# Attention and feed-forward on one core: six exponential slots instead of four, and tile 7 turned one step later

**Profile.** How to read it: one execution, slowest core, us unless ns; L and a number is a source line. 1 busy time by engine, 2 the same in 40 slices (tenths; PEclk the granted TensorE clock), 3 DMA queues, 4 the chain that set the end, 5 groups by cost and what they waited for, 6 DMA issues and landing times.

```text
span 1125.3 us, 21967 instructions
## 1 busy us (share of the span) xinstructions
PE 1042.6 (93%) x7411; PEld 675.1 (60%) x7411; DVE 931.2 (83%) x1588; ACT 740.5 (66%) x1666; POOL 564.9 (50%) x902
## 2 busy tenths in 40 slices
PE   7899999999999999999999999999999999997653
PEld 5566666666666666666666666666666666654442
DVE  5988888888888888888888888888888888888397
ACT  5777666676677666766677666766666667665354
POOL 5355565555555665555555655555556655542200
PEclk9999999999999999999999999999999999999887
DMA  5355556655455555554455565544555565545311
GB/s 157 80 114 123 132 122 137 141 119 120 110 119 125 128 129 141 131 116 116 111 125 129 123 141 137 119 116 115 119 126 128 132 142 126 120 111 125 84 38 37
DMA packets 74193, 134.05 MB, mean 119 GB/s; under 512 B 26849, under 2 KB 36833, under 8 KB 74081
## 3 DMA queue, kind: packets, MB, share of 16 engines
q1 hardware_dynamic: 73504, 132.26, 50.3%
q10 hardware_dynamic: 576, 0.39, 0.1%
HBM read 21.17 MB, written 2.36 MB: 21 GB/s over the span
## 4 chain that ended last, share of the span: by engine, by line
PE 62%; DVE 19%; issue 11%; ACT 4%; POOL 1%; SPq 1%; DMA 1%; DVEq 0%; ACTq 0%; POOLq 0%
PE ps_s L775 26%; PE ps_x L829 22%; DVE tile L600 7%; DVE stage L609 7%; PE ps_x L788 6%; PE ps_x L840 4%; PE ps_x L711 2%; ACT pt L506 2%; ACT full L467 1%; DVE stats L624 1%; POOL tile L363 1%; SPq L315 1%; ACT tile L459 1%; DVE recips_sb L619 1%; DVE pt L646 1%
## 5 line engine op out<-in xcount | busy, mean ns | idle before, releaser
L600 DVE TENSOR_SCALAR_CACHE_REDUCE tile<-ps_s 128x1024 f32<-128x1024 f32 x512 | 606.7, 1221 | 153.2 <-PE ps_s L775 149.7
L459 ACT ACTIVATE tile<-tile,neg_max 128x640 f32<-128x640 f32 (+7 forms) x512 | 397.2, 777 | 211.8 <-POOL tile L363 211.7
L775 PE MATMUL ps_s<-ks,qs 64*128 64x512 f32 x3072 | 424.7, 408 | 11.0 <-DVE tile L600 7.7
L363 POOL TENSOR_SCALAR_AFFINE_SELECT tile<-tile 128x128 f32<-128x128 f32 x512 | 149.9, 293 | 454.3 <-DVE tile L600 453.4
L775 PEld LDWEIGHTS ps_s<-ks,qs 64*128 64x128 f32 x3072 | 269.4, 184 | 131.0 <-issue 49.4
L829 PE MATMUL ps_x<-pt,vs 128*64 128x256 f32 (+1 forms) x2560 | 270.4, 362 | 0.1
L609 DVE STREAM_TRANSPOSE stage<-tile 128x640 f32<-128x640 f32 (+3 forms) x256 | 253.5, 1019 | 0.1
L829 PEld LDWEIGHTS ps_x<-pt,vs 128*64 128x64 f32 x2560 | 173.6, 137 | 108.4 <-issue 34.9
L788 PE MATMUL ps_x<-ident,tile 128*128 128x128 f32 x640 | 117.8, 290 | 13.6 <-ACT full L467 11.9
L788 PEld LDWEIGHTS ps_x<-ident,tile 128*128 128x128 f32 x640 | 69.3, 140 | 96.8 <-issue 43.5
L711 PE MATMUL ps_x<-xs,ws 128*128 128x512 f32 x381 | 119.2, 422 | 0.3 <-DVE xs L575 0.3
(11 more groups left out here) (75 smaller groups left out, 559.4 us busy)
## 6 DMA issues: line engine op xcount, KB each, us to landing
pt<-stage SPq DMA_DIRECT2D x512, 120.0 KB, 3.3
pt<-stage SPq DMA_DIRECT2D x512, 88.0 KB, 2.1
rb<-recips SPq DMA_DIRECT2D x64, 256.0 KB, 4.1
out<-y SPq DMA_DIRECT2D x4, 512.0 KB, 3.2
y<-in_L_attn_x SPq DMA_DIRECT2D x3, 512.0 KB, 8.2
pt<-in_L_attn_Wkv SPq DMA_DIRECT2D x2, 384.0 KB, 6.4
pt<-in_L_attn_x SPq DMA_DIRECT2D x2, 256.0 KB, 4.3
wos<-in_L_attn_Wo SPq DMA_DIRECT2D x1, 512.0 KB, 7.2
```

The lines of the kernel that those rows point to most:

```text
L363: pool.affine_select(out=block_of, in_=block_of, compare_op=ALU.is_ge, fill=fill, base=0, pattern=[[-1, P]], channel_multiplier=1).then_in ...
L459: act.activation(cols, cols, ACT.Exp, bias=neg_max[:, at:at + 1], scale=-1.0, accum_out=sums[:, p % 2, a, t:t + 1]).then_inc(s_exp, 1)
L600: dve.tensor_scalar(tile[:, at, :], ps_s[scores_at(p, t, a)][:, :], -SCALE, None, ALU.mult, ALU.min, accum_out=neg_max[:, at:at + 1]).then ...
L775: ins = mm(ps_s[scores_at(p, t, a)][:, c * HALF:(c + 1) * HALF], qs[rows, p % 2, qh, t * P:(t + 1) * P], ks[rows, p % 2, kh, c * HALF:(c + ...
```

**Old kernel.**

| | before |
|---|---|
| median of 3 runs | 1128.13 us |
| profiled execution | 1127.08 us, span 1125.3 us |
| TensorE matmul busy | 1042.6 us (93%) |
| VectorE busy | 931.2 us (83%) |
| ScalarE busy | 740.5 us (66%) |
| GpSimd busy | 564.9 us (50%) |
| L600 evacuations, VectorE | 606.7 us, 512 of 1221 ns |
| L609 turns, VectorE | 253.5 us, 256 of 1019 ns |
| L459 exponentials, ScalarE | 397.2 us, 512 of 777 ns |
| L315 moves, to landing | 3.3 us (120 KB), 2.1 us (88 KB) |

**Task.**

```python
# x: (4, 1024, 128); 16 heads of 64; Wq (128, 1024), Wkv (128, 2048), Wo (1024, 128); FFN weights 128 x 128
def attn(x, Wq, Wkv, Wo, bo):
    q, k, v = heads(x @ Wq), heads((x @ Wkv)[..., :1024]), heads((x @ Wkv)[..., 1024:])
    s = einsum('bhid,bhjd->bhij', q * 64 ** -0.5, k)
    gm = max(s, axis=-1, keepdims=True)                 # over all columns, masked ones too
    p = where(triu(ones((N, N), bool), 1), 0.0, exp(s - gm))
    out = einsum('bhij,bhjd->bhid', p, v) / (sum(p, axis=-1, keepdims=True) + 1e-8)
    return merge(out) @ Wo + bo

def ffn(x, W_r, W_k, W_v, mu_r, mu_k):
    x_prev = concatenate([zeros((B, 1, C)), x[:, :-1]], axis=1)
    r = sigmoid((mu_r * x + (1 - mu_r) * x_prev) @ W_r)
    k = (mu_k * x + (1 - mu_k) * x_prev) @ W_k
    return r * (square(relu(k)) @ W_v)

x = layernorm(x + attn(x, ...))
x = layernorm(x + ffn(x, ...))
```

**Change tried.**

`tile` has six slots (three steps of two heads) instead of four, so an evacuation waits for the turn of the tile three steps back. VectorE turns tile 7 of the pair before after both evacuations of step 1 (head 0) and between the evacuations of step 2 (head 1); before, this was after the evacuations of step 0 and between those of step 1. For the last pair, the turn of head 1 now comes behind the first batch's first normalization. The values' buffer `vs` shrinks from 16 to 12 key tiles: the first four tiles keep two places in turn, the last four have one, and ScalarE's copy into these waits for the last product of the pair just before.

```diff
@@ -19,7 +19,7 @@
 SCALE = DH ** -0.5
 EPS_SUM = 1e-8
 EPS_LN = 1e-5
-RING = 4
+RING = 6
 XSLOTS = 2
 MASKED = 3.0e38
 
@@ -62,6 +62,11 @@
 
 def slot_of(p, t, a):
     return 2 * ((TILES * p + t) % (RING // 2)) + a
+
+
+def v_place(i, j):
+
+    return i % 2 * 4 + j if j < 4 else 4 + j
 
 
 def scores_at(p, t, a):
@@ -134,7 +139,7 @@
         wos = sb("wos", [P, PAIRS, C])
         qs = sb("qs", [P, 2, 2, N], F32R)
         ks = sb("ks", [P, 2, 2, N], F32R)
-        vs = sb("vs", [P, 2, TILES, 2, P])
+        vs = sb("vs", [P, 12, 2, P])
         tile = sb("tile", [P, RING, N])
         neg_max = sb("neg_max", [P, RING])
         sums = sb("sums", [P, 2, 2, TILES])
@@ -469,8 +474,9 @@
             def take_v(i, n):
                 act.wait_ge(s_vproj, 4 * i + n + 1)
 
-                at_least(act, s_pv[2], 2 * (i - 1))
-                act.activation(vs[:, i % 2, 2 * n:2 * n + 2, :, :],
+                at_least(act, s_pv[2], 2 * (i - 1) if n < 2 else 2 * i)
+                at = v_place(i, 2 * n)
+                act.activation(vs[:, at:at + 2, :, :],
                                ps_x[BANK["v", i, n]][:, :].rearrange("p (t e c) -> p t e c", t=2, e=2), ACT.Copy
                                ).then_inc(s_vs, 1)
 
@@ -590,7 +596,7 @@
 
             def evacuate(p, t, a):
 
-                q, u = (p, t - 2) if t >= 2 else (p - 1, t + TILES - 2)
+                q, u = (p, t - 3) if t >= 3 else (p - 1, t + TILES - 3)
                 if u in BLOCKWISE:
                     at_least(dve, s_turned, 8 * q + 2 * (u - 4) + a + 1)
                 else:
@@ -650,7 +656,7 @@
                 for t in range(TILES):
                     if p < ALL_PAIRS:
                         evacuate(p, t, 0)
-                    if t == 1 and p > 0:
+                    if t == 2 and p > 0:
                         turn_tile(p - 1, TILES - 1, 1)
                     if p < ALL_PAIRS:
                         evacuate(p, t, 1)
@@ -659,11 +665,11 @@
                     if t == X_AT and p < ALL_PAIRS:
                         for b, c in x_half(p):
                             low_of_tokens(b, c)
-                    q, u = (p, t - 1) if t > 0 else (p - 1, TILES - 1)
-                    if 0 <= q < ALL_PAIRS and u in BLOCKWISE:
-                        turn_tile(q, u, 0)
-                        if u < TILES - 1:
-                            turn_tile(q, u, 1)
+                    if t == 1 and p > 0:
+                        turn_tile(p - 1, TILES - 1, 0)
+                    if t > 0 and p < ALL_PAIRS and t - 1 in BLOCKWISE:
+                        turn_tile(p, t - 1, 0)
+                        turn_tile(p, t - 1, 1)
                     if p == ALL_PAIRS and t == SUMS_AT:
                         first_moments(0)
                         normed(0, 0, x1[0], tokens(ps_s[0][:, :]), f_x1)
@@ -827,7 +833,7 @@
 
                                 moving = pt_unit(u)[:, :, at + 32 * (final + j):at + 32 * (final + j) + 32]
                             ins = mm(bank[a * DH:(a + 1) * DH, cols + (j == final) * P:cols + 2 * P],
-                                     vs[:, p // 2 % 2, j, p % 2, a * DH:(a + 1) * DH], moving,
+                                     vs[:, v_place(p // 2, j), p % 2, a * DH:(a + 1) * DH], moving,
                                      start=(j == 0), stop=(j == final))
                 ins.then_inc(s_pv[k], 1)
 
```

**After the run.** Run time stayed within half a per cent, down by 0.18%.

The changed kernel takes 1126.24 us (median of 20 runs, 1125.42 to 1127.45), the kernel before 1128.14 us beside it: a ratio of 0.9982, interval 0.9975 to 0.9989. It is faster by 1.9 us, where 12 us were forecast.

What follows compares the result with a forecast made beforehand. The prediction took TensorE, 93% busy, to bound the steady part. Its sum was 1128.1 - 11.5 (keys' copy) - 1.5 (first pairs) + 0.5 (tail) = 1115.6 us, forecast as 1116 us, range 1110 to 1125.

Steps and rivals of the forecast that it cites:

- TensorE bounds the steady part, and only its waits count: Steady part: TensorE is 93% busy, VectorE 83% with slack; the change pays only where it ends or makes a TensorE wait.
- The wait for the keys' copy goes, worth 11.5 us: Ordinary pairs: with evacuations first, ScalarE's copy of projected keys starts some 0.6 us earlier, covering TensorE's 0.49 us wait: about -11.5 us.
- The turns cost nothing, as they fall into VectorE's wait of 1.6 us for scores in step 3 and its neighbours: Each pair: tile 7's moved turns fall into VectorE's 1.6 us wait for scores around step 3; no cost entered the sum.
- The slots give nothing in steady state: Implied for steady pairs: the third slot pair entered the sum only with the first two pairs' evacuation waits, perhaps 1.5 us.
- The first two pairs give back 1.5 us: First two pairs: 5.1 us of TensorE's evacuation waits; a third slot pair and later turns give back perhaps 1.5 us.
- The late turn in the tail costs 0.3 to 1 us: Kernel's end: tile 7's last half is turned after the first normalization, near 1040.3 rather than 1034.8, costing 0.3 to 1 us.
- The values' new places add no wait: Values' buffer: its new places were said to add no wait; no cost entered the sum.

**Why the prediction was wrong.**

The forecast was 1116 us, range 1110 to 1125; the time is 1126.24 us, 1.9 us below the kernel before. The direction was right. The gain of 12 us was not: a term of about 9 us was missing from the sum.

**The main cause of the small gain.** The change gains 11.0 us in 24 of the 32 head pairs and loses 9.1 us in six. The six are those in which VectorE also computes the low part of transposed tokens (`low_of_tokens`). The change puts the first turn of tile 7 behind that task, which waits for ScalarE, so VectorE stands still 1.39 us with a turn ready to run. With only these two swapped, the turn first, the kernel took 1119.27 us; with the old order in those six pairs alone it took 1115.65 us, and they fell from 200.47 to 189.56 us together.

**TensorE bounds the steady part, and only its waits count.** This fits the runs. VectorE is 83% busy, and still 0.3 us of it in a pair made the pair 0.3 us longer (31.60 us against 31.88), because its evacuation is the start of the chain that ends TensorE's wait.

**The wait for the keys' copy goes, worth 11.5 us.** The wait did go, and by the path that was forecast: the evacuations come first, and TensorE's transposes start with no idle time. The 24 ordinary pairs gained 11.0 us, close to the term, but partly by luck. From one step's scores to the next, step 1 of an ordinary pair is 0.16 us shorter (3.68 instead of 3.84 us) and step 2 is 0.67 us shorter (3.83 instead of 4.50), about 20 us over the 24 pairs and not 11.5. Step 3 is 0.38 us longer (3.63 instead of 3.25), which takes back 9 us. The idle time of TensorE in these pairs shows the exchange. Gone are 11.9 us for the keys' copy, 4.9 us for copies ahead of the output projection and 3.0 us for evacuations; new are 8.1 us for copies of turned tiles and 8.2 us for exponentials. That is a net 3.5 us; most of the rest of the 11.0 us lies in stretches that the records count as busy (746.0 us before, 739.0 us after), and why these shrank is not shown.

**The turns cost nothing, as they fall into VectorE's wait of 1.6 us for scores in step 3 and its neighbours.** This is the step that failed and that cost the range. It was read from an ordinary pair and taken to hold in all. In the six pairs the token work stands ahead of the first turn, and there the moved turns cost 10.9 us against the same six slots with the old order (200.47 us against 189.56). A hint was at hand: TensorE's list of waits counted the wait for the keys' copy 24 times in 32 pairs, and the other pairs were not looked at. Even in the ordinary pairs the turns were not free, as step 3 grew by 0.38 us with the new order. With six slots and the old order it takes 3.25 us, as before the change.

**The slots give nothing in steady state.** This was implied, as a further slot pair entered only with 1.5 us in the first two pairs, and it failed as a general statement. With four slots the evacuation behind each turn of tile 7 waited for that very turn, and it started 0.11 to 0.12 us later for it. With six slots and the old order the kernel took 1118.77 us, and the 24 ordinary pairs gained 7.5 us by that alone; with this one wait put back it took 1127.12 us. The changed kernel has such waits again, one step later: in step 2 head 1's evacuation starts 1.27 us after the start of the turn ahead of it. What they cost there was not measured.

**The first two pairs give back 1.5 us.** Wrong in sign: pair 0 went from 28.43 to 28.37 us, and pair 1, which is one of the six, from 31.46 to 33.50 us. TensorE's waits for evacuations in the first 80 us were 5.1 us before and 5.4 us after.

**The late turn in the tail costs 0.3 to 1 us.** The last moves began 0.34 us after the queue's task ahead of them ended, and before the change 0.09 us after it. When, in the kernel that turns first in the six pairs, the last turn was also put back ahead of the first normalization, the time was 1118.57 us against 1119.27, with overlapping intervals, so a cost of this size is possible and not shown.

**The values' new places add no wait.** Consistent with the runs: no row names such a wait, and with the places kept and the one wait put back, the time is that of the kernel before (ratio 0.9993, interval 0.9983 to 1.0002).

**What to carry to other kernels.**

Cut the span into its repeated units and look for the ones that differ, since a reordering that helps most units can lose most of its gain in a few; here six pairs of 32 lost 9.1 of 11.0 us. In an in-order queue, put work that is ready ahead of work that waits for another engine, and check what the new neighbour of a moved instruction is. When an instruction waits only because it reuses the buffer that its own engine has just read, one more buffer is worth trying even if the profile shows no idle time there. Then check that a reordering does not bring the same wait back at another place, as it did here. And when a sum comes out near the measured time, compare it step by step: here two errors of about 9 us, in steps 1 and 2 and in step 3, nearly cancelled in the ordinary pairs.

**What the runs showed of the hardware.**

A wait on VectorE's own instruction right ahead costs time that the view does not mark as idle. After a 128x1024 turn, the evacuation started 1.22 and 1.28 us after the turn's start with the wait, and 1.11 and 1.16 us without it; with the wait added again, 1.22 and 1.27 us. Without the wait it started 0.08 us ahead of the turn's recorded end. Two such waits in each pair, put back, cost 8.4 us over the kernel, 1127.12 against 1118.77 us (taken on two chips, on which the kernel before took 1128.03 and 1127.96 us). The Trainium skill, on the page "VectorE: DVE Perf Modes", section "The DRAIN you can't avoid", says of a chain of copies that the semaphore costs nothing extra, and also that an instruction that is not held starts earlier. The runs agree with the second statement. The first is about copies, of which the runs have no such chain; for a turn followed by an evacuation a semaphore's wait did cost, 0.11 to 0.12 us each time.

The end of the kernel depends on TensorE's clock, which differed between the profiled executions. The last two matmuls of attention's output projection took 2.07 us after the change and 1.12 us before it:

```profile
1056.81 2.07 PE L846 MATMUL ps_x<-ot,wos 128*128 128x512 f32 x2 [2.44 <-POOL ot L376]
```
```profile
1058.05 1.12 PE L840 MATMUL ps_x<-ot,wos 128*128 128x512 f32 x2 [2.43 <-POOL ot L371]
```

The granted clock of the ten microseconds from 1050 us was 0.83 after the change (between the levels of 1.2 and 2.4 GHz) and 1.00 before it. In the ten microseconds from 1040 us it was 0.51 in both, the lower level, behind some 10.5 us in which TensorE waited for GpSimd. In the kernel with the old order in the six pairs the same two matmuls took 1.13 us, at a granted clock of 1.00. So the lead of 1.9 us at the last evacuation is not in the profiled execution's own time (1127.28 us, above the median of 1126.24); why the clock rose later in that execution is not shown.
